# Graph network stack, attention: probabilities' two parts side by side under one 512-column matmul

## What was changed

The two parts of the transposed probabilities, `pt_h` and `pt_l`, become the halves of one tensor `pt`. The two matmuls that have the values' high part as weights (256 columns each, of `pt_h` and of `pt_l`) become one of 512 columns, whose result fills PSUM bank 6. The third, the values' low part with `pt_h`, adds 256 columns to the first half, as before. When a pair is done ScalarE copies the second half to `o_s` and VectorE adds the first half to it, at the end of its even step, behind the mask of the next row tile.

```diff
-        pt_h = sb("pt_h", [P, NT + RO, P], fp32r)
-        pt_l = sb("pt_l", [P, NT + RO, P], fp32r)
+        pt = sb("pt", [P, 2, NT + RO, P], fp32r)
...
+        pt_h = pt[:, 0]
+        pt_l = pt[:, 1]
...
-        def pt_pair(pt, u):
+        def pt_pair(u):
             second = NT + u % RO
-            return pt[:, u:second + 1:second - u, :]
+            return pt[:, :, u:second + 1:second - u, :]
...
-                o = psum[:, 6, 0:PT2].rearrange("p (t i) -> p t i", i=P)
+                o = psum[:, 6, :].rearrange("p (s t i) -> p s t i", s=2, i=P)
                 for u in range(4 * block, 4 * block + 4):
-                    for v, probs in ((v_h, pt_h), (v_h, pt_l), (v_l, pt_h)):
-                        last = nc.tensor.matmul(o, v[:, u, :], pt_pair(probs, u),
-                                                start=(u == 0 and v is v_h and probs is pt_h),
-                                                stop=(u == NT - 1 and v is v_l))
+                    nc.tensor.matmul(o, v_h[:, u, :], pt_pair(u), start=(u == 0), stop=False, skip_group_check=True)
+                    last = nc.tensor.matmul(o[:, 0], v_l[:, u, :], pt_pair(u)[:, 0], start=False, stop=(u == NT - 1),
+                                            skip_group_check=True)
...
+            def stage_rows(layer, T):
+                ve.wait_ge(o_half, NT // 2 * layer + pair_of(T) + 1)
+                nc.vector.tensor_tensor(o_s[:, :], psum[:, 6, 0:PT2], o_s[:, :], ALU.add)\
+                  .then_inc(o_staged, 1)
...
                     if q == 2 and normed(T) is not None:
                         finish_norm(layer, normed(T))
+                if T >= 4 and T % 2 == 0:
+                    stage_rows(layer, T)
...
-                    nc.scalar.activation(o_s[:, :], psum[:, 6, 0:PT2], ACT.Copy).then_inc(o_staged, 1)
+                    nc.scalar.activation(o_s[:, :], psum[:, 6, PT2:2 * PT2], ACT.Copy).then_inc(o_half, 1)
```

More of the change, by code:

```diff
@@ L250, in build_gnn_stack @@
         pv_done = sem("pv_done")
+        o_half = sem("o_half")
         o_staged = sem("o_staged")
```

## The program it belongs to

```python
def _agnn(x, a, beta):
    x_norm = x / jnp.clip(jnp.linalg.norm(x, axis=-1, keepdims=True), EPS, None)
    scores = beta[0] * (x_norm @ x_norm.T)
    scores = jnp.where(a > 0, scores, NEG_INF)
    attn = jax.nn.softmax(scores, axis=-1)
    return attn @ x

h = _leaky(_agnn(x, a, beta1))
h = _leaky(_agnn(h, a, beta2))
```

## Where the time went without the edit

| | before |
|---|---|
| median of 3 runs | 2372.83 us |
| lowest to highest | 2369.67 to 2372.9 us |
| the profiled execution's own time | 2369.87 us |
| its span | 2368.1 us |
| mean granted TensorE clock | 0.989 |
| TensorE busy, whole span | 2301.6 us (97%) |
| TensorE busy from 2000 to 2340 us (attention, second round) | 337.88 of 340 us |
| VectorE busy there | 303.61 us |
| ScalarE busy there | 221.28 us |

### One profiled run, no edit

How to read it: one execution, slowest core, us unless ns; L and a number is a source line. 1 busy time by engine, 2 the same in 40 slices (tenths; PEclk the granted TensorE clock), 3 DMA queues, 4 the chain that set the end, 5 groups by cost and what they waited for, 6 DMA issues and landing times. The chain is left out here.

```text
span 2368.1 us, 33689 instructions
## 1 busy us (share of the span) xinstructions
PE 2301.6 (97%) x12860; PEld 1974.5 (83%) x12860; DVE 2038.7 (86%) x2711; ACT 1606.6 (68%) x2047; POOL 275.3 (12%) x323
## 2 busy tenths in 40 slices
PE   8999998999999999999999889999999799999997
PEld 5888876788888888888888779999998699999996
DVE  5878997999988888888899888888888689999995
ACT  6777775777777666677777666666667566666664
POOL 1000012111000000000043401111111111111111
PEclk9999999999999999999999999999999899999999
DMA  9999997899999999999999744444444345544440
GB/s 385 399 361 363 388 345 274 331 365 375 382 379 380 345 345 341 343 377 378 363 358 365 278 134 145 143 146 147 147 146 143 126 141 150 152 150 148 150 132 14
DMA packets 108141, 623.73 MB, mean 263 GB/s; under 512 B 12752, under 2 KB 13136, under 8 KB 50640
## 3 DMA queue, kind: packets, MB, share of 16 engines
q1 hardware_dynamic: 103344, 608.22, 71.1%
q0 software_dynamic: 4640, 13.38, 1.7%
HBM read 613.16 MB, written 8.39 MB: 262 GB/s over the span
## 5 line engine op out<-in xcount | busy, mean ns | idle before, releaser
L648 DVE TENSOR_TENSOR low_ring<-raw_ring,high_ring 128x2048 fp32r<-128x2048 f32 x439 | 1001.0, 2290 | 152.1 <-ACT high_ring L1104 92.9
L1104 ACT ACTIVATE high_ring<-raw_ring 128x2048 fp32r<-128x2048 f32 x320 | 611.2, 1915 | 204.8 <-PE psum L475 200.0
L470 PE MATMUL psum<-high_ring,xs 128*128 128x512 f32 x1280 | 505.7, 395 | 0.0
L471 PE MATMUL psum<-high_ring,xs 128*128 128x512 f32 x1280 | 498.6, 389 | 0.0
L1262 ACT ACTIVATE pt_h<-psum 128x512 fp32r<-128x512 f32 x512 | 296.2, 599 | 283.3 <-PE psum L582 272.5
L965 DVE TENSOR_TENSOR pt_l<-psum,pt_h 128x512 fp32r<-128x512 f32 x512 | 341.5, 687 | 109.6 <-ACT pt_h L1262 103.1
L570 PE MATMUL psum<-pt_h,xs 128*128 128x256 f32 x2048 | 421.5, 289 | 2.3 <-DVE pt_l L965 2.2
L475 PE MATMUL psum<-low_ring,xs 128*128 128x512 f32 x1280 | 344.5, 391 | 8.7 <-DVE low_ring L648 8.7
L570 PEld LDWEIGHTS psum<-pt_h,xs 128*128 128x128 f32 x2048 | 334.1, 190 | 12.4 <-DVE pt_l L965 7.6
L553 PE MATMUL psum<-xs,q_h 128*128 128x512 f32 x1024 | 305.9, 421 | 17.7 <-DVE q_l L943 12.2
L953 DVE CUSTOM_DVE_ANT_0 ring<-psum,ring 128x1024 f32<-128x1024 f32 x256 | 312.1, 1219 | 5.9 <-PE psum L553 5.9
(11 more groups left out here) (153 smaller groups left out, 2027.5 us busy)
## 6 DMA issues: line engine op xcount, KB each, us to landing
raw_ring<-in_adj_t_dram SPq DMA_DIRECT2D x320, 1024.0 KB, 5.0
ring<-in_adj_dram SPq DMA_DIRECT2D x256, 512.0 KB, 3.8
raw_ring<-in_adj_r_dram SPq DMA_DIRECT2D x64, 1024.0 KB, 6.0
raw_ring<-in_adj_dram SPq DMA_DIRECT2D x63, 1024.0 KB, 7.0
x_d<-tmp_r POOLq DMA_DIRECT2D x16, 256.0 KB, 5.1
xr<-x_d POOLq DMA_DIRECT2D x8, 256.0 KB, 7.3
h_d<-hy POOLq DMA_DIRECT2D x16, 128.0 KB, 2.3
x_s<-x_d POOLq DMA_DIRECT2D x16, 128.0 KB, 4.5
```

What stands on the lines that cost most here:

```text
L470: nc.tensor.matmul(o, xs[p % 2][:, 0, u, :], high[:, j, :], start=(u == 0), stop=False)
L471: nc.tensor.matmul(o, xs[p % 2][:, 1, u, :], high[:, j, :], start=False, stop=False)
L648: nc.vector.tensor_tensor(flat(low_tile(T)), raw_tile(T), flat(high_tile(T)).bitcast(fp32), ALU.subtract).then_inc(low_made, 1)
L1104: nc.scalar.activation(flat(high_tile(T)), raw_tile(T), ACT.Copy).then_inc(high_made, 1)
```

## On the chip

The edit hardly moved the run time (+0.2%).

| | before | after |
|---|---|---|
| median of 15 runs | 2371.41 us | 2376.42 us |
| lowest to highest | 2369.67 to 2374.51 us | 2374.95 to 2379.0 us |
| ratio, 95% interval | | 1.002 [1.0013, 1.0027] |

A forecast was written before the change was run, and what follows sets the result against it. The prediction took TensorE to bound the attention. Merged matmuls at -8 us and TensorE's waits for the VectorE addition at +13 us summed to +5 us: 2378 us, range 2364 to 2386.

The forecast's parts named there:

- TensorE bounds the attention: Attention: TensorE is the limit, and its columns stay: twelve times 256 a block before, four times 512 and four times 256 after.
- the change saves only what a matmul costs beyond its columns: Product of values and probabilities: a third of its matmuls go, with whatever each costs beyond its columns.
- a block of the product would take 0.03 us less, 8 us in all: TensorE, 256 blocks of both rounds: a block takes 1.41 us instead of 1.44 us, some 8 us less in all.
- the addition takes 0.42 us: VectorE, end of the even step: the new addition of 256 columns takes about 0.42 us a pair, by a like one.
- TensorE loses 0.40 us of it in every pair, 13 us in all: TensorE, waiting on VectorE: most of the addition's 0.42 us is lost, say 0.40 us in each of 32 pairs, 13 us.
- Hardly any slack: Low part of the probabilities: it ended at 1926.74 us, against 1926.91 for the scores ahead of the product waiting for it.
- both `o_s` and the low part come late: Behind the mask: the `o_s` transposes make TensorE wait about 0.2 us; the masked maximum and low part move too.
- TensorE can't win it back: Attention: TensorE cannot recover the lost time, being busy everywhere else.
- a 512-column matmul might come down to 0.216 us: Product, strongest way to a faster kernel: fewer weight loads around it save 0.09 us a block, 23 us, ending near 2363 us.
- both terms: Whole kernel: -8 us from fewer matmuls on TensorE and +13 us from the VectorE addition.
- the two likelier outcomes: Whole kernel: chance 0.33 for within 0.2% and 0.41 for slower by over 0.2%; faster by over 0.2% had 0.26.

## Afterwards

### Why the prediction was right, and what of it was mis-sized

The main cause of the 5.0 us: the new VectorE addition delays TensorE by about 10 us, and the merged matmul gives back only 5 us. The addition stands in a stretch of VectorE's queue that runs without a gap, and at the end of that stretch TensorE waits, for `o_s` and for the low part of the probabilities. With the addition but the matmuls of 256 columns as before, the kernel took 10.4 us longer than before (2382.69 us); with the 512-column matmul but no addition it took 5.1 us less (2367.27 us). Together that is +5.3 us, against the measured +5.0.

- That TensorE bounds the attention, and that the change saves only what a matmul costs beyond its columns: right. The columns are the same and the 1,024 matmuls that went saved 5 us.
- That a block of the product would take 0.03 us less, 8 us in all: the mechanism was right, the size too large. The chain shows 0.23 us for the matmul of 512 columns and 0.12 us for the one of 256, as predicted; a block takes 1.40 to 1.42 us. The step that failed is the block before the change, put at 1.44 us from one row; the seven blocks of that chain took 1.42 to 1.44 us, 1.43 in the mean. About 0.02 us over 256 blocks is some 5 us, what the merge measured alone. A small difference of two long times can't be taken from single rows rounded to 0.01 us. The Trainium skill, in "TensorE: Matmul & The Clock Gate", section "Wait — 56ns, not 53.3ns?", gives a fixed cost of about 2.5 ns a matmul beyond its columns. Here 1,024 matmuls fewer saved some 5 ns each (2.5 to 7 by the interval of the run without the addition), about twice that figure. With each of them a weight load went too, and no run shows which of the two the time belongs to.
- That the addition takes 0.42 us: right as its duration, the median is 0.418 us. That TensorE loses 0.40 us of it in every pair, 13 us in all: right in kind, somewhat too large. It costs 10.4 us with the matmuls of 256 columns, and 2376.42 - 2367.27 = 9.2 us with the merged ones, taken across two sets of runs; over 32 pairs that is 0.29 to 0.33 us. The step that failed is the price, for which the duration was taken. VectorE's next instruction starts 0.33 us after the addition starts, ahead of its end (0.33 to 0.34 us in 29 of the 32 pairs), so the queue behind it moves by 0.33 us, not 0.42. The rows before the change had the like: the masked maximum started 0.60 us after a mask that lasted 0.68 us. "Hardly any slack" held: nearly the whole of the 0.33 us was lost in each pair.
- That both `o_s` and the low part come late: right. TensorE's weight loads waited 8.7 us for `o_s` and 10.5 us for the low part, where it had been 1.5 and 7.0. The two rounds differ: in the first the new wait is mostly for the low part, in the second, where the weight loads had waited 0.32 us a pair for the low part before the change already, it is for `o_s`. With the addition moved ahead of the mask `o_s` came in time and nothing was won: 2376.67 us, with 17.3 us of waits for the low part. What counts is the length of the whole stretch, not the order in it.
- That TensorE can't win it back: right as the kernel stood, since the delay came again in every pair. It did not have to be lost at all, though: with the 0.68 us mask moved out of the stretch, and VectorE's work the same, the changed kernel took 2364.93 us and the unchanged one 2368.1 us. The same change is then worth -3.2 us. So it is the place in the queue that costs, not the amount of VectorE's work.
- That a 512-column matmul might come down to 0.216 us, the way to a faster kernel: it did not happen; the chain shows 0.23 us.

That the forecast of +5 us met the measured +5.0 us is in part luck: both terms were too large by about 3 us, and these errors cancel. The forecast time, 2378 us, is 1.6 us too high, since it was added to a median of three runs (2372.83 us) that fifteen runs put at 2371.41 us. The measured +0.21%, interval 0.13 to 0.27%, lies on the border of the two likelier outcomes, within 0.2% and slower by more.

### What to carry to other kernels

An engine that is 90% busy on average can have stretches without any slack and others with room. Here an added instruction of 0.42 us cost 0.3 us a time in the first and next to nothing in the second. Its price is how much later the next instruction of its queue starts (0.33 us), not how long it lasts. Follow the queue from what the bounding engine delivers to what it next waits for, and see whether something that nobody waits for (here a mask for a later tile) stands in between. When a change joins matmuls of the same columns, expect only a few nanoseconds for each matmul that goes (about 5 here), and measure these over many groups, not from one row.

### What the runs showed of the hardware that was not expected

A GpSimd addition of 256 columns (0.74 us, both inputs and the output in SBUF) went with a longer VectorE `tensor_scalar` in SBUF, the mask, wherever that began 0.07 us behind it: 1.22 us instead of 0.68, in 14 pairs of the first round. Over the masks of that round the mean rose from 0.687 to 0.750 us. Where the mask had begun 0.25 to 0.3 us ahead, in 12 pairs of the second round, the mask took its 0.68 us and the GpSimd addition about 1.0 us instead of 0.74. The Trainium skill states in "SBUF — State Buffer", section "Who interferes with whom", that GpSimd shares a pair of ports with VectorE, that such a `tensor_scalar` may need it, and that whoever comes second is blocked for the other's whole instruction; this trace agrees in kind, with 0.54 us lost by the mask where the two overlapped for 0.67 us. So moving work from VectorE to GpSimd does not always take it out of VectorE's queue.

A VectorE instruction starts a little before the one ahead of it ends, by these traces: 0.33 us after the start of an addition that lasts 0.42 us, 0.60 us after that of a mask of 0.68 us.
